# Respacing VectorE's side work over a batch, with two tiles' softmax two batches ahead

**Trace summary.** How to read it: one execution, slowest core, us unless ns; L and a number is a source line. 1 busy time by engine, 2 the same in 40 slices (tenths; PEclk the granted TensorE clock), 3 DMA queues, 4 the chain that set the end, 5 groups by cost and what they waited for, 6 DMA issues and landing times.

```text
span 2079.7 us, 23795 instructions
## 1 busy us (share of the span) xinstructions
PE 1930.4 (93%) x8132; PEld 1535.2 (74%) x8132; DVE 1646.4 (79%) x2418; ACT 932.9 (45%) x1111; POOL 1575.7 (76%) x1316
## 2 busy tenths in 40 slices
PE   0857989999899989999899998999899999999997
PEld 0326777878788768887778786887688887888886
DVE  7596999679995899969996799959998579843333
ACT  0214444454444544445444644445544555444442
POOL 0104878878788878888788887888788888988886
PEclk9978999999999999999999999999999999999999
DMA  9755999989899999999899898999999797989997
GB/s 358 263 182 140 282 264 294 288 255 303 257 304 264 273 285 273 295 266 286 254 298 283 258 312 254 305 260 277 272 283 261 194 234 201 241 219 235 234 230 175
DMA packets 150071, 541.33 MB, mean 260 GB/s; under 512 B 17088, under 2 KB 17600, under 8 KB 149952
## 3 DMA queue, kind: packets, MB, share of 16 engines
q1 hardware_dynamic: 113088, 405.59, 56.7%
q0 software_dynamic: 36864, 134.23, 34.1%
HBM read 405.54 MB, written 134.22 MB: 260 GB/s over the span
## 4 chain that ended last, share of the span: by engine, by line
PE 56%; DVE 36%; issue 4%; DMA 2%; ACT 1%; SPq 0%; POOLq 0%; POOL 0%; ACTq 0%; DVEq 0%
PE ps_y L294 14%; PE ps_y L296 14%; PE ps_y L295 14%; DVE low L564 7%; DVE rest L573 6%; DVE xs L517 6%; DVE o_sb L623 5%; DVE y_lo L617 4%; PE ps_out L318 4%; PE ps_out L320 4%; PE ps_out L319 4%; DVE work L543 2%; DMA stage<-x_time_dram 2%; DVE work L544 1%; DVE sneg L525 1%
## 5 line engine op out<-in xcount | busy, mean ns | idle before, releaser
L481 POOL TENSOR_TENSOR o_sb<-o_sb,x_nat 128x512 f32<-128x512 f32 x512 | 666.1, 1331 | 316.0 <-DVE o_sb L623 199.5
L294 PE MATMUL ps_y<-adj_hi,xt_hi 128*128 128x512 f32 x2048 | 816.1, 399 | 26.0 <-DVE adj_lo L581 26.0
L295 PE MATMUL ps_y<-adj_lo,xt_hi 128*128 128x512 f32 x2048 | 800.7, 391 | 0.0
L296 PE MATMUL ps_y<-adj_hi,xt_lo 128*128 128x512 f32 x2048 | 800.6, 391 | 0.0
L471 POOL TENSOR_TENSOR xt_lo<-xt_in,xt_hi 128x512 fp32r<-128x512 f32 x512 | 683.3, 1366 | 125.9 <-ACT xt_hi L424 125.9
L623 DVE TENSOR_TENSOR o_sb<-ps_out,emb_sb 128x1024 f32<-128x1024 f32 x256 | 311.7, 1217 | 335.5 <-PE ps_out L320 335.5
L436 ACT CAST y_hi<-ps_y 128x1024 fp32r<-128x1024 f32 x256 | 259.0, 1012 | 574.0 <-PE ps_y L296 574.0
L294 PEld LDWEIGHTS ps_y<-adj_hi,xt_hi 128*128 128x128 f32 x2048 | 387.6, 189 | 114.6 <-DVE adj_lo L581 26.7
L295 PEld LDWEIGHTS ps_y<-adj_lo,xt_hi 128*128 128x128 f32 x2048 | 387.2, 189 | 88.4 <-issue 8.1
L296 PEld LDWEIGHTS ps_y<-adj_hi,xt_lo 128*128 128x128 f32 x2048 | 386.6, 189 | 81.7
L430 ACT COPY x_nat<-bias_e 128x1024 f32<-128x1024 f32 x256 | 269.4, 1052 | 172.8 <-POOL o_sb L481 127.2
(11 more groups left out here) (71 smaller groups left out, 992.4 us busy)
## 6 DMA issues: line engine op xcount, KB each, us to landing
xt_in<-xt_dram SPq DMA_DIRECT2D x256, 512.0 KB, 4.7
x_nat<-x_dram POOLq DMA_DIRECT2D x256, 512.0 KB, 8.2
out_dram<-o_sb SPq DMA_DIRECT2D x256, 512.0 KB, 5.1
stage<-x_time_dram SPq DMA_DIRECT2D x224, 512.0 KB, 8.3
stage<-x_dram SPq DMA_DIRECT2D x32, 512.0 KB, 4.4
cw_sb<-cw_dram SPq DMA_DIRECT2D x1, 1024.0 KB, 7.7
cwa_sb<-cwa_dram SPq DMA_DIRECT2D x1, 1024.0 KB, 9.9
memT_sb<-mem_t_dram SPq DMA_DIRECT2D x1, 256.0 KB, 5.8
```

What stands on the lines that cost most here:

```text
L294: nc.tensor.matmul(o, xt_hi[:, g % XS, s, i, :], hi, start=i == 0, stop=False)
L295: nc.tensor.matmul(o, xt_hi[:, g % XS, s, i, :], lo, start=False, stop=False)
L296: last = nc.tensor.matmul(o, xt_lo[:, g % XS, s, i, :], hi, start=False, stop=i == NT - 1)
L481: nc.gpsimd.tensor_tensor(o_sb[:, g % OB, s, :], o_sb[:, g % OB, s, :], x_nat[:, g % XN, s, :], ALU.add).then_inc(row_done, 1)
```

**Timings so far.**

- median of 3 runs: 2082.11 us (2082.01 to 2082.31)
- the profiled execution: time, span: 2081.47 us, 2079.7 us
- busy: TensorE, VectorE, ScalarE, GpSimd: 93%, 79%, 45%, 76% of the span
- chain of waits: TensorE, VectorE, issue, DMA, ScalarE: 56%, 36%, 4%, 2%, 1%
- HBM traffic: 405.54 MB read, 134.22 MB written

**Task.**

```python
xw = einsum('bcnt,dc->bdnt', x, W_w) + W_b              # x: B=8, C=128, N=512, T=64
x_in = transpose(xw, (0, 3, 2, 1)); h = x_in.sum(axis=1)
e = h @ a_vec[:c] + transpose(h @ a_vec[c:])            # N x N
adj1 = softmax(relu(h @ memory.T / sqrt(c)))
adj2 = softmax(relu(h @ h.T / sqrt(c)))
adj_f = stack([adj1, adj2], -1) @ fc_w[0] + fc_b[0]
adj_w = softmax(e * cw + adj_f * cwa)
adj = adj_w * (mask of the int(0.8 * 512) largest of each row)
xh = einsum('bcnt,bnm->bcmt', xw, adj)
xh = einsum('bcnt,cd->bdnt', xh, theta)
out = einsum('bcnt,dc->bdnt', xh, conv_w) + conv_b
return out * emb + x
```

**Modification.** The program gets a start-up pass (b = -2, from unit 45), and the side work of step-batch b now makes tiles 0 and 1 of batch b+2 (units 49 and 52) and tiles 2 and 3 of batch b+1 (units 10 and 16). Searches are spread over 30 units each. Batch 1 is an exception, with constants of its own (those with _1): all its four tiles are made during batch 0, since its h comes later. The pieces of one tile's making stand two units apart instead of one, and the first term of the logits is a piece of its own. The 32 time sums stand 11/8 units apart instead of 7/4. In the beginning h is taken on ScalarE ahead of the first casts of x, and the first scores no longer wait for e, which is made for batch 0 in another PSUM buffer.

```diff
-MAKE = [5, 7, 24, 27]
-SEARCH = [15, 15, 37, 37]
-MASK = [36, 37, 58, 59]
-PROJECT_H, PROJECT_WH = 57, 59
-
-
-def rounds_at(u):
-    return [(i, n) for i in range(NT) for n in range(ROUNDS) if SEARCH[i] + 5 * n // 3 == u]
+
+MAKE = [49, 52, 10, 16]
+SEARCH = [0, 0, 30, 30]
+SPREAD = [30, 30, 30, 30]
+MASK = [31, 32, 60, 61]
+
+MAKE_1 = [5, 8, 22, 26]
+SEARCH_1 = [20, 20, 38, 38]
+SPREAD_1 = [18, 18, 20, 20]
+MASK_1 = [38, 39, 59, 60]
+PROJECT_H, PROJECT_WH = 45, 47
+PROJECT_WH_0 = 50
+
+
+def making(b, u, offset):
+
+    tiles = [(b + 2, i) for i in (0, 1) if b + 2 != 1 and MAKE[i] + offset == u]
+    if b + 1 == 1:
+        tiles += [(1, i) for i in range(NT) if MAKE_1[i] + offset == u]
+    else:
+        tiles += [(b + 1, i) for i in (2, 3) if MAKE[i] + offset == u]
+    return [(a, i) for a, i in tiles if 0 <= a < B]
+
+
+def searching(b, u):
+    start, spread = (SEARCH_1, SPREAD_1) if b + 1 == 1 else (SEARCH, SPREAD)
+    if not 0 <= b + 1 < B:
+        return []
+    return [(b + 1, i, n) for i in range(NT) for n in range(ROUNDS) if start[i] + n * spread[i] // ROUNDS == u]
...
+def project_wh_at(r):
+    return PROJECT_WH_0 if r == 0 else PROJECT_WH
 
 
 def chunks_at(u):
-    return [j for j in range(CHUNKS) if 7 * j // 4 + 1 == u]
+    return [j for j in range(CHUNKS) if 11 * j // 8 == u]
 
 
 def refills_at(u):
-    return [j for j in range(CHUNKS) if 7 * j // 4 + 3 == u]
+    return [j for j in range(CHUNKS) if 11 * j // 8 + 2 == u]
...
+        def wh_banks(r):
+            return ps_y[1] if r == 0 else ps_adj
...
             def scores(a, i):
-                if i == 0:
+                if a == 0 and i == 0:
+                    pe.wait_ge(h_sb, 1)
+                elif i == 0:
                     pe.wait_ge(erow_ready, a + 1)
                     pe.wait_ge(wh1_ready, a + 1)
-                    if a > 0:
-                        pe.wait_ge(bias_ready, a)
                 else:
                     pe.wait_ge(relu_done, a * NT + i)
+                if a > 0 and i == (0 if a == 1 else 2):
+                    pe.wait_ge(bias_ready, a)
...
             def sum_bias(b):
-                if b + 1 < B:
-                    pe.wait_ge(erow_ready, b + 2)
+                if b == 0:
+                    pe.wait_ge(relu_done, NT)
+                    pe.wait_ge(erow_ready, 2)
                 else:
-                    pe.wait_ge(relu_done, B * NT)
+                    pe.wait_ge(relu_done, (b + 1) * NT + 2 if b + 1 < B else B * NT)
...
+            for u in range(PROJECT_H, UNITS):
+                side(-2, u)
             for g in range(2):
                 split_x(g)
-            take_h(0)
-            take_e(0)
             for u in range(UNITS):
-                side(0, 1, u)
+                side(-1, u)
...
+            def first_term(a, i):
+                if a > 0:
+                    dve.wait_ge(alo_ready, (a - 1) * NT + i + 1)
                 if i == 0:
-                    if a > 0:
-                        dve.wait_ge(alo_ready, a * NT)
                     dve.wait_ge(erow_ready, a + 1)
                     dve.wait_ge(wh1_ready, a + 1)
+                step(V.scalar_tensor_tensor(prob[:, i, :], e_row[:, :], wh1[:, i:i + 1], cw_sb[:, i, :], ALU.add, ALU.mult))
+
+            def attention(a, i):
                 w0, w1 = work[:, i % WB, 0, :], work[:, i % WB, 1, :]
-                step(V.scalar_tensor_tensor(prob[:, i, :], e_row[:, :], wh1[:, i:i + 1], cw_sb[:, i, :], ALU.add, ALU.mult))
...
+            def side(b, u):
+                found = [(a, i, n, smallest(a, i, n)) for a, i, n in searching(b, u)]
+                for a, i, n, step_of_max in found:
+                    mark(a, i, n, step_of_max)
+                for a, i in making(b, u, 2):
+                    score_max(a, i)
+                for a, i in making(b, u, 3):
+                    first_term(a, i)
+                for a, i in making(b, u, 4):
+                    coefficients(a, i)
+                for a, i in making(b, u, 6):
+                    attention(a, i)
+                for a, i in making(b, u, 8):
+                    row_max(a, i)
+                for a, i in making(b, u, 10):
+                    row_reciprocal(a, i)
+                for a, i in masking(b, u, 0):
+                    apply_mask(a, i)
+                for a, i in masking(b, u, 2):
+                    low_adj(a, i)
+                r = b + 2
+                if 1 < r < B:
                     for j in chunks_at(u):
-                        if r != 1:
-                            add_time(r, j)
-                    if u == PROJECT_WH + 1:
-                        take_wh1(r)
+                        add_time(r, j)
+                if r < B and u == project_wh_at(r) + 1:
+                    take_wh1(r)
...
```

More of the change, by code:

```diff
@@ L35, with masking @@
 MARK = -2.0
-MAKE = [5, 7, 24, 27]
-SEARCH = [15, 15, 37, 37]
-MASK = [36, 37, 58, 59]
-PROJECT_H, PROJECT_WH = 57, 59
-def rounds_at(u):
-    return [(i, n) for i in range(NT) for n in range(ROUNDS) if SEARCH[i] + 5 * n // 3 == u]
+MAKE = [49, 52, 10, 16]
[20 more added lines that the diff above has]
+    return [(b + 1, i, n) for i in range(NT) for n in range(ROUNDS) if start[i] + n * spread[i] // ROUNDS == u]
+def masking(b, u, offset):
+    start = MASK_1 if b + 1 == 1 else MASK
+    return [(b + 1, i) for i in range(NT) if 0 <= b + 1 < B and start[i] + offset == u]
+def project_wh_at(r):
+    return PROJECT_WH_0 if r == 0 else PROJECT_WH
 def chunks_at(u):
-    return [j for j in range(CHUNKS) if 7 * j // 4 + 1 == u]
+    return [j for j in range(CHUNKS) if 11 * j // 8 == u]
 def refills_at(u):
-    return [j for j in range(CHUNKS) if 7 * j // 4 + 3 == u]
+    return [j for j in range(CHUNKS) if 11 * j // 8 + 2 == u]
 def build(nc, x, xt, x_time, w_nat, w_t, w_b, theta_t, conv_t, conv_b, mem_t, a_vec, cw, cwa, fc, emb, out):
@@ L159, in stage_slots @@
             return stage[:, c % STAGE, :, :].rearrange("p n t -> p (n t)").rearrange("p (k n) -> p k n", n=N)
+        def wh_banks(r):
+            return ps_y[1] if r == 0 else ps_adj
         def sums_done(r):
             return CHUNKS * (r + 1 if r == 0 else r)
-        def at(start, u, offset):
-            return [i for i in range(NT) if start[i] + offset == u]
         block = ctx.enter_context(nc.Block())
@@ L253, in project_wh @@
                 pe.wait_ge(h_sb, r + 1)
-                nc.tensor.matmul(ps_adj[:, 1, :], a_sb[:, 1:2].to_broadcast([P, P]), hT[:, :], start=True, stop=True)
+                banks = wh_banks(r)
+                nc.tensor.matmul(banks[:, 1, :], a_sb[:, 1:2].to_broadcast([P, P]), hT[:, :], start=True, stop=True)
                 for i in range(NT):
-                    last = nc.tensor.matmul(ps_adj[:, 0, i:i + 1], hT[:, i * P:(i + 1) * P], a_sb[:, 0:1], start=True, stop=True)
+                    last = nc.tensor.matmul(banks[:, 0, i:i + 1], hT[:, i * P:(i + 1) * P], a_sb[:, 0:1], start=True, stop=True)
                 last.then_inc(wh_ps, 1)
             def scores(a, i):
-                if i == 0:
+                if a == 0 and i == 0:
+                    pe.wait_ge(h_sb, 1)
+                elif i == 0:
                     pe.wait_ge(erow_ready, a + 1)
                     pe.wait_ge(wh1_ready, a + 1)
-                    if a > 0:
-                        pe.wait_ge(bias_ready, a)
                 else:
                     pe.wait_ge(relu_done, a * NT + i)
+                if a > 0 and i == (0 if a == 1 else 2):
+                    pe.wait_ge(bias_ready, a)
                 h_i = hT[:, i * P:(i + 1) * P]
@@ L280, in side @@
                         project_h(r)
-                    if u == PROJECT_WH:
+                    if u == project_wh_at(r):
                         project_wh(r)
+                for a, i in making(b, u, 0):
+                    scores(a, i)
             def node(g, s):
@@ L321, in channel_mix @@
                 last.then_inc(mix_done, 1)
-            project_h(0)
-            project_wh(0)
+            for u in range(PROJECT_H, UNITS):
+                side(-2, u)
             for u in range(UNITS):
-                side(0, 1, u)
+                side(-1, u)
             for g in range(STEPS + 2):
@@ L330, in _ @@
                     node(g, 0)
-                    side(b + 1, b + 2, u)
+                    side(b, u)
                     node(g, 1)
@@ L337, in _ @@
                 if g < STEPS:
-                    side(b + 1, b + 2, u + 1)
+                    side(b, u + 1)
         @block.scalar
@@ L365, in take_e @@
                 act.wait_ge(wh_ps, r + 1)
-                nc.scalar.copy(e_row[:, :], ps_adj[:, 1, :]).then_inc(erow_ready, 1)
+                nc.scalar.copy(e_row[:, :], wh_banks(r)[:, 1, :]).then_inc(erow_ready, 1)
             def relu(a, i):
@@ L397, in high_adj, with side @@
                 nc.scalar.copy(adj_hi[:, a % 2, i, :], prob[:, i, :]).then_inc(ahi_ready, 1)
[L399 to L412, removed]
+            def side(b, u):
```

(43 more changed lines are left out.)

**Forecast.** TensorE was taken to bound the batches except where VectorE's side work is crowded. Batches 1 to 6 (-36 us), batch 0 (+12 us) and the start (-12 us) sum to -36 us: 2046 us, range 2020 to 2076 us.

**Outcome.** The kernel now needs 1.1% less time.

| | before | after |
|---|---|---|
| median | 2082.21 us (2082.01 to 2084.27, 4 runs) | 2059.91 us (2052.33 to 2065.74, 4 runs) |
| ratio | | 0.9886, 95% interval 0.9868 to 0.9904 |
| profiled execution, span | 2079.7 us | 2050.5 us |
| VectorE busy | 1646.4 us | 1680.9 us |

The kernel is 1.1% faster.

A forecast was written before the change was run, and what follows sets the result against it.

The forecast's parts named there:

- TensorE sets the pace: In the running batches, TensorE bounds the time except where VectorE's side work is crowded; a batch lasts about 240 us.
- VectorE's crowded stretches cost 10 us a batch: First two of a batch's four windows: VectorE-bound, 60 matmuls lost, about 13 us, of which about 10 us can be won.
- Six of these 10 us are won in each of batches 1 to 6: Batches 1 to 6: evener VectorE work wins 6 of the 10 us in each, -36 us.
- the sum of VectorE's work: In each batch: almost no work is removed; VectorE's 209 us fits into 230 us if it is even.
- Batch 0 becomes 12 us longer: Batch 0: denser first search and making of six tiles for batches 1 and 2, +12 us.
- the two terms: Batch 0: 3.9 us a step, not 3.2, in its first search of 9 steps; 13 us of making on top.
- The start gains 12 us: Beginning: first scores can begin near 54 us, not 69.59 us; VectorE's searching after them stays; -12 us.
- Sum -36 us, 2046 us: Whole kernel: -36 for batches 1 to 6, +12 for batch 0, -12 for the start, near 2046 us.
- The rival: Time sums: VectorE waits for chunks wanted in 44 units, not 56; 8 us a batch, about 2125 us; slower 0.12.

**Why the kernel became faster, and by less than it could.**

**The main cause.** VectorE's work for the next batch was crowded into two thirds of a batch, so that TensorE, which otherwise sets the pace, waited for the scaling of its results. The change moves the making of two tiles into the batch before and spreads each search over 30 of 64 units, and a batch falls from 241.4 to 237.4 us (mean of batches 1 to 5). TensorE's waits for the scaling fell from 50.2 to 31.3 us. That evenness is at work was shown with the disturbance below nearly constant: with the making spaced by one unit, putting the searches back into 22 units each took the batches from 232.8 to 236.9 us and the median from 2033.75 to 2047.33 us. So the 4.0 us of a batch are a balance of three parts: from 241.4 to 236.9 us by the new places of the making and of the time sums, with one unit between the pieces and searches over 22 units each (21 before); on to 232.8 us by spreading the searches; and back to 237.4 us by the two-unit spacing. Besides, the start became 15.6 us shorter and batch 0 11.9 us longer.

**Why a batch gained 4 us and not 11.** With GpSimd's addition of x cut to 64 of 512 columns, the changed kernel's batches lasted 230.1 us; with it in full, 237.4 us. The timelines of VectorE and of GpSimd in the changed kernel show what happens. VectorE:

```profile
1332.50 1.22 DVE L654 TENSOR_TENSOR y_lo<-ps_y,y_hi 128x1024 fp32r<-128x1024 f32 x1
1333.63 5.73 DVE L579 SCALAR_TENSOR_TENSOR work<-work,coef 128x512 f32<-128x512 f32 x1
1339.40 0.69 DVE L580 TENSOR_TENSOR work<-work,cwa_sb 128x512 f32<-128x512 f32 x1
...
1348.88 5.75 DVE L617 TENSOR_TENSOR adj_lo<-prob,adj_hi 128x512 fp32r<-128x512 f32 x2
```

GpSimd in the same stretch:

```profile
1333.52 2.79 POOL L513 TENSOR_TENSOR o_sb<-o_sb,x_nat 128x512 f32<-128x512 f32 x2
1336.02 2.78 POOL L503 TENSOR_TENSOR xt_lo<-xt_in,xt_hi 128x512 fp32r<-128x512 f32 x2
1338.50 1.14 POOL L507 DMA_DIRECT2D x_nat<-x_dram  x1
```

The weighted sum began at 1333.63 us, 0.11 us after the beginning of a train of four GpSimd instructions that follow each other without a gap (two additions of x, and the low parts of x for two time slices). It ended at 1339.36 us, 0.6 us after the last of them ended (1338.80 us); the same instruction takes 0.74 us where nothing is in its way (the shortest in the trace). It didn't come in between two instructions of the train. This hits in each of batches 1 to 5 after: a weighted sum of 5.7 us, one of 3.3 us, and the two low parts at the batch's end, 5.75 us together. TensorE waited for the latter at the start of the next batch:

```profile
1354.08 0.50 PE L326 MATMUL ps_y<-adj_hi,xt_hi 128*128 128x512 f32 x1 [1.76 <-DVE adj_lo L617]
```

In all, VectorE's five kinds of instructions that read two large SBUF tensors (two-input instructions: the first term of the logits, the weighted sum, its product with cwa, the mask and the low part of the adjacency) took 236.5 us, against 199.7 us before. Two of these groups before (busy us, mean ns of one):

```profile
L543 DVE SCALAR_TENSOR_TENSOR work<-work,coef 128x512 f32<-128x512 f32 x32 | 50.6, 1583 | 0.9 <-ACT work L383 0.7
L581 DVE TENSOR_TENSOR adj_lo<-prob,adj_hi 128x512 fp32r<-128x512 f32 x32 | 43.9, 1394 | 0.1
```

After the change they took 73.4 us (2294 ns) and 62.1 us (1956 ns). Their work is the same; the 37 us more are waiting, and VectorE's busy time hides it (1680.9 us after, 1646.4 us before). In the trace after, 94 of the 160 two-input instructions took longer than 0.9 us, and each of the 94 began while a GpSimd tensor instruction was running; of the other 66, one did. The Trainium skill, page "SBUF — State Buffer", section "Who interferes with whom", says that a VectorE instruction with two SBUF inputs contends with a GpSimd instruction that reads SBUF, over a pair of ports that one of them locks. The trace agrees: instructions with one SBUF input keep their time (the replacement took 674 ns before and 675 ns after), and cutting GpSimd's addition of x brought the two-input time to 152.3 us.

**The two-unit spacing.** It did nothing good in the batches. VectorE's waits for ScalarE inside the making (4.7 us a batch) did go, but putting this spacing alone into the kernel before made it slower, 2090.39 us, where 3.1 us a batch of waiting for GpSimd's addition of the logits took their place. Taking it out of the changed kernel made that faster, 2033.75 us instead of 2059.91 us, although 4.9 us of waits inside the making came back in each batch. With one unit, the two-input time is 172.1 us. Only the start is better with two units: from the first scores to batch 0's bias, which VectorE makes in step 1, it took 107.4 to 108.0 us in the changed kernel and in two variants of it with two units, and 110.9 and 112.2 us in the two variants with one. Why the pieces meet GpSimd's trains more often with two units, the runs don't tell; the order of VectorE's instructions sets their phase to GpSimd's, and no rule for that was found.

**The prediction, point by point.**
- TensorE sets the pace, VectorE's crowded stretches cost 10 us a batch. The pace and the size were right: with the change and GpSimd's addition of x narrow, a batch lost 11.3 us of its 241.4, and TensorE waited for nothing in it. The cause was only in part the crowding; another part was VectorE's waiting for GpSimd, which the prediction doesn't name.
- Six of these 10 us are won in each of batches 1 to 6, -36 us. The direction was right, the term was too large: -25.2 us, 4.2 us a batch. The step that failed is the sum of VectorE's work, taken as the same after the change (209 us a batch). From one batch's step 1, where VectorE makes the bias, to the next one's VectorE was busy 210.8 us before and 216.4 us after (mean of batches 1 to 5), and the two-input instructions alone rose from 26.8 to 33.0 us a batch. They were priced at their times of before, which already held waits for GpSimd, and these depend on where the instructions fall. Batch 6 is a case of its own: the making of two tiles has moved out of it, and in four kernels with the change it took the same 223.9 us, with two-input times from 13.9 to 20.8 us; its gain doesn't hang on these waits.
- Batch 0 becomes 12 us longer, by its dense first search and two more tiles' making. Measured +11.9 us, and this hit is in part luck: the 12 us weren't added up from the two terms, and with GpSimd's addition of x narrow batch 0 was only 6.2 us longer than before, so that nearly half of it hangs on waiting for GpSimd. The windows show VectorE full and TensorE short in that search (in the same places of batch 0 before, TensorE issued 231 and 247 matmuls):

```profile
221.00:281.00 60.00, 56.57 (x236) 44.92 (x235) 58.86 (x96) 29.37 (x38) 45.16 (x39) 0.97 0.96 298
281.00:341.00 60.00, 53.47 (x218) 42.65 (x217) 59.81 (x101) 25.23 (x29) 44.73 (x38) 0.94 0.92 273
```

- The start gains 12 us, as the first scores can begin near 54 us and not at 69.59 us. They began at 53.72 us, and the start gained 15.6 us. With h and e alone moved ahead of the casts it gained 2.5 us, so the rest of the order was needed; 3 to 5 us of it belong to the two-unit spacing, which the prediction doesn't name.
- Sum -36 us, 2046 us. The traces differ by 29.2 us and the medians by 22.3 us; 2059.91 us lies in the range of 2020 to 2076 us.
- The rival, that VectorE would wait for the chunks that it sums over time, now wanted in 44 units and not 56, for about 2125 us (8 us for each of six batches, with the other terms, gives 2130 us). It didn't come: VectorE's idle time before the time sums was 11.3 us over the run, 11.8 us before, nearly all of it ahead of batch 0, and the transfers went up to 318 GB/s over a window of 60 us.

**What stays open.** The four runs after lie 13.4 us apart; those with GpSimd's addition narrow lie 1.1 us apart. That fits waits that depend on a phase, but only one execution of each has a trace, so it isn't shown. With searches in 22 units and one unit between the pieces, a batch is still 4.5 us shorter than before. The two-input time is 19.8 us a batch there and was 26.8 us, so less waiting for GpSimd may be the whole of it; but neither the earlier time sums nor the new places of the making were tried alone. And with the two-unit spacing alone, batches 2 to 5 are 0.8 us longer than before, at about the same two-input time and shorter waits inside the making; the cause of that is not known.

**What to carry to other kernels.**

Before VectorE's work is moved, its instructions should be split into those with one and those with two SBUF inputs: the price of the second kind is that of the place where they stand, and a trace of the old order doesn't give it for the new one. A busy time that rises while the work stays the same is waiting; the ratio of an instruction's mean to its shortest time (2294 ns to 739 ns here) shows it. Where one of several parts of a change is only meant to relax waits, it should be timed alone: here it took away nearly 5 us of idle time a batch and cost more than that.

**What was not expected of the hardware.**

- A VectorE instruction with two SBUF inputs that came 0.11 us after the first of four GpSimd instructions waited for all four, 5.73 us for one of 0.74 us.
- A DMA share of about 1 was no limit here: 289 GB/s at 1.01 before, 318 GB/s at 1.02 after, and with GpSimd's addition narrow:

```profile
1186.00:1246.00 60.00, 60.00 (x266) 49.70 (x265) 59.88 (x90) 27.79 (x31) 35.63 (x45) 1.00 1.04 339
```

In that window VectorE was busy 59.88 us of 60, and TensorE still issued 266 matmuls, as many as in the fullest window before (267).
